# Plain attention loop: scores of the next head before the transposes of the normalised rows

### What does this kernel compute?

```python
def _attention(h, wq, bq, wk, bk, wv, bv, wo, bo):
    q = (h @ wq + bq).reshape(b, s, H, HD).transpose(0, 2, 1, 3)
    ...                                  # k, v likewise; rotary embedding on q and k
    scores = jnp.einsum('bhqd,bhkd->bhqk', q, k) / math.sqrt(HD)
    scores = jnp.where(causal[None, None], scores, jnp.finfo(jnp.float32).min)
    probs = jax.nn.softmax(scores, axis=-1)
    out = jnp.einsum('bhqk,bhkd->bhqd', probs, v)
    return out.transpose(0, 2, 1, 3).reshape(b, s, H * HD) @ wo + bo
```

### What does the change do?

In each slot TensorE's order of the first two steps is swapped. Nothing else differs, on any engine.

```diff
             def slots(n, first, last):
                 for j in range(4):
-                    prob_turn(n, j)
                     if not (last and j == 3):
                         score(n + (j + 1) // 4, (j + 1) % 4)
+                    prob_turn(n, j)
                     if not (last and j >= 2):
                         turn(n + (j + 2) // 4, (j + 2) % 4)
                     if not (first and j == 0):
                         out_project(n - (j == 0), (j - 1) % 4)
                     attend(n, j)
                     if not last:
                         project(n + 1, j)
                         v_project(n + 1, j // 2, j % 2)
```

### What does the profiler show before the change?

The page is one execution under the profiler, slowest core; times in us unless marked ns, Lnnn a source line. Parts: engine busy times, 40 slices in busy tenths (PEclk is TensorE's granted clock), DMA queues, the critical chain, the costliest instruction groups (busy, mean ns, idle before and its releaser), DMA issues. The chain is left out here.

```text
span 832.2 us, 25048 instructions
## 1 busy us (share of the span) xinstructions
PE 709.9 (85%) x6965; PEld 579.9 (70%) x6965; DVE 668.9 (80%) x1893; ACT 571.8 (69%) x1717; POOL 526.3 (63%) x662
## 2 busy tenths in 40 slices
PE   3424799999999999999845999999999999984787
PEld 2423677777777777777734788888888888872455
DVE  5987788888888888888867788888888888876687
ACT  6912677877788877777733677777777777773623
POOL 2711566777666766666664877777777777763223
PEclk9656999999999999999987999999999999996889
DMA  8301010000000000000013000000000000000000
GB/s 306 102 13 33 2 28 26 25 25 25 25 25 25 25 25 25 25 25 25 20 13 107 9 8 6 6 6 8 11 6 6 6 6 6 6 8 25 1 26 26
DMA packets 32429, 23.53 MB, mean 28 GB/s; under 512 B 6800, under 2 KB 30480, under 8 KB 31888
## 3 DMA queue, kind: packets, MB, share of 16 engines
q1 hardware_dynamic: 32400, 23.17, 9.5%
HBM read 22.11 MB, written 1.05 MB: 28 GB/s over the span
## 5 line engine op out<-in xcount | busy, mean ns | idle before, releaser
L1754 POOL TENSOR_TENSOR rope_a<-rope_a,rope_b 128x512 f32<-128x512 f32 x64 | 81.5, 1273 | 45.0 <-DVE rope_b L1632 44.8
L1408 PE MATMUL ps<-w_fqkv,hT 128*128 (+1 forms) x768 | 97.9, 278 | 1.5 <-DVE hT L247 1.5
L1747 POOL TENSOR_TENSOR rope_a<-qk_raw,tab_cos 128x512 f32<-128x512 f32 x64 | 82.3, 1285 | 22.9 <-DVE qk_raw L1616 20.8
L1022 ACT ACTIVATE prob<-ps,exp_bias,small 128x192 f32<-128x192 f32 (+1 forms) x128 | 71.2, 560 | 19.7 <-DVE exp_bias L1163 17.9
L1408 PEld LDWEIGHTS ps<-w_fqkv,hT 128*128 (+1 forms) x768 | 72.9, 99 | 12.3 <-DVE hT L247 1.9
L1272 POOL TENSOR_TENSOR rope_b<-rope_b 128x256 f32<-128x256 f32 x64 | 46.7, 729 | 50.6 <-DVE rope_b L1147 50.6
L1544 ACT ACTIVATE prob<-prob,neg_max 128x128 f32<-128x128 f32 (+1 forms) x128 | 57.2, 448 | 25.1 <-DVE neg_max L1649 23.0
L913 PE MATMUL ps<-probT,vpair 128*128 128x128 f16 (+1 forms) x768 | 64.1, 233 | 11.8 <-DVE probT L1180 10.4
L913 PEld LDWEIGHTS ps<-probT,vpair 128*128 (+1 forms) x768 | 52.8, 98 | 20.3 <-DVE probT L1180 18.0
L886 PE MATMUL ps<-kT,qkT 128*128 (+2 forms) x576 | 63.2, 238 | 0.0
L1537 ACT ACTIVATE qkT<-ps 128x512 f16<-128x512 f32 x64 | 38.2, 598 | 31.7 <-PE ps L1435 31.7
(11 more groups left out here) (230 smaller groups left out, 2180.5 us busy)
## 6 DMA issues: line engine op xcount, KB each, us to landing
w_fo<-in_L_xattn_wq SPq DMA_DIRECT2D x2, 1024.0 KB, 9.9
w_fo<-in_L_xattn_wo SPq DMA_DIRECT2D x2, 1024.0 KB, 5.6
piece<-in_L_ffn_wq SPq DMA_DIRECT2D x16, 128.0 KB, 2.2
piece<-in_L_ffn_wk SPq DMA_DIRECT2D x16, 128.0 KB, 2.2
piece<-in_L_ffn_wv SPq DMA_DIRECT2D x16, 128.0 KB, 2.3
piece<-in_L_ffn_wo SPq DMA_DIRECT2D x16, 128.0 KB, 2.2
piece<-in_L_ffn_we SPq DMA_DIRECT2D x32, 64.0 KB, 1.8
x<-in_x SPq DMA_DIRECT2D x2, 512.0 KB, 6.4
```

The costliest lines, as they stand in the source:

```text
L1022: nc.scalar.activation(m.prob[:, j % 2, a0:a1], bank(2, a0, a1), ACT.Exp, bias=m.exp_bias[:, j % 2, t:t + 1], scale=rq[:, j, t:t + 1], acc ...
L1408: last = nc.tensor.matmul(bank(j % 2, 256 * t, 256 * t + 256), hT[:, a, c, bass.ds(b * S + t * P, P)], m.w_fqkv[:, w, c, 0:2, bass.ds(h * ...
L1747: nc.gpsimd.tensor_tensor(m.rope_a[:, j % 2], qk_raw[j % 2], m.tab_cos[:].rearrange("p t k d -> p t (k d)"), ALU.mult).then_inc(s["ra"], 1)
L1754: nc.gpsimd.tensor_tensor(m.rope_a[:, j % 2], m.rope_a[:, j % 2], m.rope_b[:, j % 2], ALU.add).then_inc(s["rope"], 1)
```

### How fast was the old version?

| | before |
|---|---|
| median of 3 runs | 835.5 us (835.15 to 835.92) |
| the profiled execution's own time | 833.94 us |
| its span in the trace | 832.2 us |
| TensorE busy over the span | 709.9 us, 85% |
| VectorE, ScalarE busy | 668.9 us, 571.8 us |
| transposes of the rows (line 1457) | 192, from 461.0 to 753.7 us |

### What did the forecast say?

TensorE, nearly always busy, was taken as the bound, so only its waits could change. Of 2 us at attend plus at most 2.4 us at the loop edge, 3 us were taken: 838.5 us, range 834.5 to 842.5.

### Faster or slower?

Run time stayed within half a per cent, up by 0.33%.

With the scores first the kernel takes 835.99 us (median of 20 runs, 834.46 to 838.61), against 833.28 us for the kernel before (20 runs, 830.66 to 835.92). The ratio is 1.0033, with a 95% interval of 1.0021 to 1.0044: slower by 2.7 us. The profiled execution took 836.85 us, its span is 835.1 us (before: 833.94 and 832.2).

The account below looks back on a forecast made before the run.

Parts of the forecast that it names:

- the two terms of its sum: Over the attention slots: about 0.06 us lost per pair, 2 us in all, plus a late V copy, 2.4 us at most.
- that second term: Slot at the loop edge: V's copy on VectorE may be late by about 0.15 us, 16 times, 2.4 us at most.
- The scores cover the wait at the transposes.: Slot after a V-copy slot: 0.49 us of score work covers the transposes' 0.32 us wait for the normalised rows.
- The wait moves to attend.: Same slot: transposes start 0.3 us late, attend's slack is used up; about 0.06 us lost per pair, 32 pairs, 2 us.
- The strongest way to the other side: Transposes' loads hide under the scores, attend gets no new wait: 0.2 us won per pair, 829 us; chance of faster 0.17.
- Earlier scores don't start the softmax earlier, as the row maximum stands behind the low half on VectorE.: On VectorE: the row maximum is taken only after the low half, so earlier scores bring the softmax no earlier start.
- At the loop edge V's copy comes late on VectorE, 0.15 us, 16 times, 2.4 us.: VectorE starts each slot some 0.2 us later against TensorE, so V's copy may be late there; 2.4 us at most.
- In the slot with V copy almost nothing changes, at most 0.06 us.: V-copy slot: the copy held the low half until about 601.84, the later transposes give 601.83; at most 0.06 us changes.

### Why was the prediction right?

The prediction was 838.5 us, 3.0 us above the 835.5 us it started from. Measured were 835.99 us and a loss of 2.7 us (ratio 1.0033, 1.0021 to 1.0044). The direction and the size were right, and the time lies in the range. Its mechanism, a wait that moves from the transposes of the normalised rows to the multiplication with V (attend), was right as well. The closeness of the size is partly luck: of the two terms of its sum one was twice too large and the other, cut down in the forecast, came in nearly whole, and that second term turned out not to be what sets the two orders apart.

The main cause of the outcome (a slot handles one head, four slots make a group, and every second slot also copies a pair of V heads): with the scores first TensorE must wait in each slot until VectorE has written the low half of the turned rows, which lets attend start 1.67 us after the transposes. Before, 1.97 us of TensorE's work lay between (the transposes themselves, scores, transposes of q and k, output projection), and in the slots without V copy no wait was left. The swap takes the 0.50 us of scores out from there; 1.47 us remain, and every slot waits 0.20 us at attend. The wait at the transposes is gone in return: the normalised rows are now ready 0.35 to 0.43 us before TensorE wants them. Idle time of the weight loads at attend went from 8.7 us in 28 waits to 19.3 us in 55, while the 8.0 us at the transposes vanished. In the looped kernels the two nearly cancel over a pair of slots (9.23 us before, 9.26 after), and 0.16 us per group of four come on top in the loop's first slot, from looped code. But the old order pays about as much for the looped code in its V-copy slots. With the loops of TensorE, ScalarE and VectorE written out a group takes 18.31 us in the old order and 18.53 in the new one: the gap of 0.23 us is all waits, 0.59 us in two slots against 0.81 us in four.

What the runs say of this: with only half of the scores ahead of the transposes the kernel took 828.48 us (ratio 0.9951), with the waits at the transposes down from 8.0 to 1.6 us (0.2 of them inside the loop) and attend's at 9.4. So it isn't scores ahead of the transposes that cost, but how many: with all of them ahead TensorE lacks work before attend, and with none it waits for the normalised rows.

Point by point:

- "The scores cover the wait at the transposes." Right: 28 waits went, and TensorE was indeed free 0.21 us before the transposes (rest of the slot 2.67 us, where the work is 2.46).
- "The wait moves to attend." Right. The estimate was 0.06 us lost per pair of slots, 2 us in all; measured were 9.262 - 9.233 = 0.03 us per pair, about 1 us over 32 pairs. (With the loops written out it is 0.11 us per pair, as the old order's V-copy slots then lose 0.08 us less.) The term was too large because the path became shorter: with their loads hidden under the scores, the transposes hand over to ScalarE's high half 0.53 us after their start instead of 0.58. The strongest way to the other side had named just this hiding; it gave 0.05 us, not the 0.2 us per pair that it needed.
- "Earlier scores don't start the softmax earlier, as the row maximum stands behind the low half on VectorE." Right: the time that ScalarE's exponent idles for the row maximum even rose, from 23.0 to 40.9 us over the program.
- "At the loop edge V's copy comes late on VectorE, 0.15 us, 16 times, 2.4 us." The size held, 0.156 us per group, but the cause was at most half right. With the loops of three engines written out the first slot took 4.632 us like the others and the kernel 833.76 us, so the loss comes from looped code. One half of it lies behind attend and has nothing to do with the V copy: five matmuls of the projection start 0.118 to 0.140 us apart instead of 0.109. Before, the same slow starts were hidden by the wait for the normalised rows. In the other half the V copy is indeed late, by 0.11 to 0.13 us, but ScalarE's high half is 0.08 us late too, and by the trace either alone would hold the low half back by 0.08 to 0.10 us. Nor does this term set the orders apart: written out, the old order gained as well (831.91 us, 18.474 to 18.307 us per group), because its V-copy slots shortened, and the gap stayed at 0.23 us per group.
- "In the slot with V copy almost nothing changes, at most 0.06 us." Right for attend's wait, which went there from 0.16 us to 0.20. (Counted from transposes to transposes such a slot went from 4.80 to 4.63 us and a plain one from 4.43 to 4.63, as the covered wait for the rows stands at the end of the first and the new one at attend in the second.) What the prediction left out is that the swaps of neighbouring slots help each other. With the scores first only in the plain slots the kernel took 837.42 us (ratio 1.0063): attend waits 0.20 us in them, and the transposes behind them, with no scores ahead, wait 0.21 us for the normalised rows, 0.47 in every second group, where VectorE's rotary multiply took 0.94 us instead of 0.68. Costs of slots can't be added one by one.

The Trainium skill's page "Perfetto Trace Analysis", section "Optimization Strategy", tells the reader to find the gaps on the contended engine and the semaphores that end them. The traces bear that out here: the two gaps, and what ends them, the normalised rows and the low half, are what the change acts on. They also show that two gaps fed by one ring must be looked at together, as closing the one at the transposes (8.0 us) opened the one at attend (8.7 to 19.3 us).

### What carries over to other kernels?

Where an engine that works through its steps in order sends data out to others and takes it back in the same slot, there are two distances to balance: the work it has between sending and taking back, and the time until the next data to be sent is ready. Moving a block across the sending shifts the wait from one to the other. Lay down both as numbers (here 0.21 us missing ahead of the transposes, 0.30 us to spare behind them) and move a piece of that size: 0.17 us of scores moved won 3.8 us, 0.50 us lost 2.7 us. Follow the rings over the other engines as well: the forecast for the scores first in plain slots only left one out and missed.

### What did the runs show that was not expected?

- The two halves of the scores took 0.17 and 0.33 us on TensorE: three 128-column matmuls 0.056 us apart and three 256-column ones 0.109 us apart, each with weights of its own.
- Writing the loops out (14 groups, three engines) didn't cost time in these runs: the ratio to the kernel before fell from 1.0033 to 1.0009 in one order, and was 0.9985 (0.9972 to 0.9997) in the other.
- Moving 0.66 us of matmuls ahead of attend in the old order cost 1.2% (843.38 us), since ScalarE, in its fixed order, normalises the next rows only after it has copied attend's result.
- VectorE's rotary multiply (128x512 in 32 bits, nothing of it changed) took 0.68 us in most slots, but 0.94 to 0.95 us in six slots of the kernel with the scores first in plain slots only, and each of these slots was 0.26 us longer. In the kernel with the transposes first and the V projection ahead of attend it took 0.90 to 0.94 us in every slot with j = 2. The cause stays open.
